# Value products of two key tiles issued as one block in the last two attention stages

**Trace summary.** One profiled execution on the slowest core, in us unless ns is written; L12 is line 12 of the kernel. 1 busy time (PEld: TensorE's weight loads), 2 busy tenths in 40 slices (PEclk: granted clock), 3 DMA queues, 4 the chain that ended last, 5 costly groups with the idle time before them and its releaser, 6 DMA issues.

```text
span 497.0 us, 6253 instructions
## 1 busy us (share of the span) xinstructions
PE 441.1 (89%) x1918; PEld 186.3 (37%) x1918; DVE 378.0 (76%) x639; ACT 286.1 (58%) x512; POOL 227.7 (46%) x226
## 2 busy tenths in 40 slices
PE   8999989898988989899888998988999888888994
PEld 3433533234332214363342423543433342333563
DVE  1788988966679897577897998599858679764285
ACT  3234453454477666744877766556786635677443
POOL 5477896651168994521589775434021011020000
PEclk8999989999989989999999999999999979999998
DMA  6736636333496424024944204230243310000101
GB/s 200 271 115 167 174 115 192 84 67 76 116 246 171 121 60 115 15 70 144 241 125 114 73 2 116 76 75 2 68 103 75 76 54 2 2 0 1 44 1 44
DMA packets 26512, 47.33 MB, mean 95 GB/s; under 512 B 5456, under 2 KB 16368, under 8 KB 26480
## 3 DMA queue, kind: packets, MB, share of 16 engines
q1 hardware_dynamic: 24512, 44.05, 33.2%
q10 hardware_dynamic: 1968, 2.88, 2.3%
HBM read 35.19 MB, written 9.96 MB: 91 GB/s over the span
## 4 chain that ended last, share of the span: by engine, by line
PE 56%; DVE 25%; ACT 8%; issue 6%; POOL 2%; ACTq 1%; DMA 0%; DVEq 0%; POOLq 0%
PE bank L658 16%; DVE MX L1665 11%; PE bank L672 10%; PE bank L733 8%; PE bank L719 6%; PE bank L710 6%; ACT PT L1235 3%; PE bank L823 3%; PE bank L690 2%; DVE W L1563 2%; DVE W L1808 1%; DVE st L1536 1%; DVE den L1685 1%; PE bank L950 1%; POOL W L1993 1%
## 5 line engine op out<-in xcount | busy, mean ns | idle before, releaser
L1665 DVE TENSOR_REDUCE MX<-bank 128x1 f32<-128x512 f32 x256 | 166.0, 682 | 70.1 <-PE bank L710 67.0
L1235 ACT ACTIVATE PT<-bank 128x512 f32<-128x512 f32 x256 | 144.8, 597 | 89.8 <-PE bank L719 84.9
L710 PE MATMUL bank<-KS,QS 96*128 96x512 bf16 x240 | 88.6, 387 | 26.5 <-DVE MX L1665 25.2
L719 PE MATMUL bank<-QS,KS 99*128 99x512 bf16 x256 | 95.7, 387 | 9.6 <-ACT PT L1235 8.1
L733 PE MATMUL bank<-PT,Vs 128*32 128x512 f32 x512 | 70.0, 620 | 4.0 <-ACT PT L1235 4.0
L1993 POOL TENSOR_TENSOR W<-qT,W 128x512 f32<-128x512 f32 x48 | 62.2, 1300 | 23.6 <-DVE W L1563 10.7
L719 PEld LDWEIGHTS bank<-QS,KS 99*128 99x128 bf16 x256 | 24.2, 97 | 99.4 <-issue 56.3
L710 PEld LDWEIGHTS bank<-KS,QS 96*128 96x128 bf16 x240 | 23.4, 98 | 73.5 <-DVE MX L1665 47.5
L1982 POOL TENSOR_TENSOR W<-kT,W 128x512 f32<-128x512 f32 x32 | 42.6, 1331 | 6.7 <-ACT kT L1082 6.7
L1563 DVE TENSOR_TENSOR_SCAN W<-bank,W 128x512 f32<-128x512 f32 x32 | 38.8, 1213 | 0.2 <-ACT bank L1097 0.2
L1808 DVE TENSOR_TENSOR_SCAN W<-bank,W 128x512 f32<-128x512 f32 x32 | 37.9, 1208 | 0.2 <-POOL W L2040 0.2
(11 more groups left out here) (229 smaller groups left out, 718.8 us busy)
## 6 DMA issues: line engine op xcount, KB each, us to landing
W<-v_rows SPq DMA_DIRECT2D x20, 512.0 KB, 9.3
k_parts<-parts SPq DMA_DIRECT2D x24, 128.0 KB, 2.3
KS<-k_parts SPq DMA_DIRECT2D x16, 192.0 KB, 3.5
q_parts<-parts SPq DMA_DIRECT2D x24, 128.0 KB, 2.4
QS<-q_parts SPq DMA_DIRECT2D x16, 192.0 KB, 3.5
cT<-in_cT SPq DMA_DIRECT2D x4, 512.0 KB, 4.4
xtok<-in_x SPq DMA_DIRECT2D x4, 512.0 KB, 10.4
W<-v_rows ACTq DMA_DIRECT2D x4, 512.0 KB, 5.8
```

The source lines that it names most:

```text
L710: pe.matmul(bank(n, b)[:, :], QS[0:NS, h, i * P:(i + 1) * P], KS[0:NS, h, :], start=True, stop=True).then_inc(filled(n, b), 1)
L719: pe.matmul(bank(name, b)[:, :], KS[0:NR, h, kt * P:(kt + 1) * P], QS[0:NR, h, :], start=True, stop=True).then_inc(filled(name, b), 1)
L1235: act.activation(PT[:, n % 2, j, :], bank(name, b)[:, :], ACT.Exp).then_inc(emptied(name, b), 1)
L1665: dve.tensor_reduce(MX[:, NT * h + i:NT * h + i + 1], bank(n, b)[:, :], AX.X, ALU.max).then_inc(emptied(n, b), 1)
```

**Starting point.**

- median of 3 runs (lowest, highest): 497.14 us (496.88, 497.94)
- profiled execution, the time from its first to its last instruction (its span): 497.0 us
- busy over the span: PE 441.1, DVE 378.0, ACT 286.1, POOL 227.7 us
- PE busy, 310 to 390 us (mostly stage 2): 73.8 of 80 us
- PE busy, 400 to 470 us (mostly stage 3): 61.2 of 70 us
- granted TensorE clock, 300 to 400 us; 400 to 410; 410 to 490: 1.00; 0.66; 1.00
- chain that ended last, by engine: PE 56%, DVE 25%, ACT 8%, issue 6%

**Computes.**

```python
Q = (decoder_input @ W_q).reshape(B, Sd, HEADS, HEAD_DIM)
K = (encoder_output @ W_k).reshape(B, Se, HEADS, HEAD_DIM)
V = (encoder_output @ W_v).reshape(B, Se, HEADS, HEAD_DIM)
scores = jnp.einsum('bqhd,bkhd->bhqk', Q, K) / jnp.sqrt(jnp.float32(HEAD_DIM))
attn = jax.nn.softmax(scores, axis=-1)
out = jnp.einsum('bhqk,bkhd->bqhd', attn, V).reshape(B, Sd, E)
return out @ W_o + b_o
```

**Patch.** In the stages of the last two batches the value rows of slots n - 2 and n - 1 are issued one behind the other in the second quarter of each even slot n from 2 to 14; the rows of slots 14 and 15 stand where they stood. The exponentials of the slots with n % 4 of 2 and 3 go to two further buffers, which are the first eight tiles of `W`, and those with n % 4 of 0 and 1 to `PT` as before. The first such write waits until the recurrence's last sums are done (`r_done`), and a buffer is waited for four slots back instead of two.

```diff
+        PW = W[:, 0:2 * NT, :].rearrange("p (a t) n -> p a t n", t=NT)
...
+        def weights(b, n):
+
+            return PW[:, n % 2] if b >= B - 2 and n % 4 > 1 else PT[:, n % 2]
...
-                    ins = pe.matmul(bank(f"pv{g}")[32 * j:32 * j + 32, :], Vs[:, kt, 4 * g + j, :], PT[:, n % 2, j, :],
+                    ins = pe.matmul(bank(f"pv{g}")[32 * j:32 * j + 32, :], Vs[:, kt, 4 * g + j, :], weights(b, n)[:, j, :],
                                     start=(kt == 0), stop=(kt == NT - 1))
...
-                        if i == 1 and n >= 1 and b is not None:
+                        if i == 1 and b is not None and b >= B - 2 and 2 <= n < H - 1:
+                            if n % 2 == 0:
+                                value_row(b, n - 2)
+                                value_row(b, n - 1)
+                        elif i == 1 and n >= (1 if b is not None and b < B - 2 else H - 1) and b is not None:
                             value_row(b, n - 1)
...
-                if j == 0:
-                    act.wait_ge(pv_done, FIRST + max(H * b + n - 1, 0))
-                act.activation(PT[:, n % 2, j, :], bank(name, b)[:, :], ACT.Exp).then_inc(emptied(name, b), 1)
+                    buffers = 4 if b == LAST or b == B - 2 and n > 3 else 2
+                    if b == B - 2 and n == 2:
+                        act.wait_ge(r_done, count(RQ, LAST, RQ))
+                    if buffers == 4 or b < B - 2 or n < 2:
+                        act.wait_ge(pv_done, FIRST + max(H * b + n + 1 - buffers, 0))
+                act.activation(weights(b, n)[:, j, :], bank(name, b)[:, :], ACT.Exp).then_inc(emptied(name, b), 1)
```

**Predicted.** TensorE was taken as the nearest limit in the last two attention stages. From 497.1 us, 1.9 for pairing and 0.7 for buffers came off and 0.5 for longer blocks was added: 495.0 us, range 491.5 to 498.2 us.

**Effect.** The kernel now needs 0.73% more time.

The changed kernel took 501.09 us (median of 18 runs), against 497.25 us for the kernel before in as many; the ratio, taken without the two longest runs of the changed kernel (504.74 and 504.08 us), is 1.0073, with a 95% interval from 1.0044 to 1.0102. The change made the kernel 0.7% slower; 495.0 us had been forecast. The profiled execution took 504.74 us, more than the median, so its differences are larger than the typical ones; it spans 502.5 us, and the profile before 497.0 us.

The account below looks back on a forecast made before the run.

Parts of the forecast that it names:

- Two rows together cost 0.23 us less than two apart: Last two attention stages: entering and leaving costs about 0.23 us per value row, paid once per pair; at most 3.2 us saved.
- The new buffers take away the wait for exponentials at odd key tiles, 0.7 of its 4.0 us: Value rows, last two attention stages: TensorE waits 4.0 us for exponentials; the new buffers were to give back 0.7 us.
- 60% of the savings lie on the path, as TensorE is the limit for two thirds of the stretch: Last two attention stages: of at most 3.2 us saved by fourteen pairs, 60% or 1.9 us was counted as shortening the kernel.
- The longer block costs 0.5 us by holding back the other engines: At each pair, a 1.9 us block holds back score and maximum matmuls; 0.5 us charged in all.
- the other side: Long blocks starve ScalarE and VectorE, 0.3 us at each pair; clock fall around 400 us lasts longer: 499 us; slower, chance 0.16.
- the theory of the clock: Experiments' theory, no chance given: a value row taken from a slot paced by maxima leaves a hole; the clock drops behind it.

**Why the prediction was wrong.**

The main cause of the loss is that value rows were taken out of slots in which they cost nothing, above all the first row of the last two stages, and what the hole did to TensorE's clock. With only that row moved from slot 1 to slot 2, in both stages, and every later row left in its place, the kernel took 499.15 us, 1.0083 of the kernel before (1.0054 to 1.0112). With the new buffers and every row in its place it took 496.77 us, 1.0011 (0.9981 to 1.0042), on the same chip. The whole change is at 1.0073. In the profile of the change the granted clock falls to half at 308 us, where it held before, and slot 3 of stage 2 begins 3.0 us late. Of these 3.0 us, 0.85 are the row itself, paid for in slot 2: that much is left in a trace with dummy work in slot 1, in which the clock held. The other 2.1 us come with the fall. The start of stage 3 shows no such loss in the traces, so what the first row costs there is open.

How much of it is the clock: span times (1 - mean clock) is the time for which the clock was withheld, span times mean clock the rest, here as medians of all executions, column by column.

| | withheld, us | the rest, us |
|---|---|---|
| kernel before (35 executions, one chip) | 9.4 | 484.4 |
| buffers alone | 9.9 | 484.1 |
| first row moved | 12.9 | 484.0 |
| whole change | 14.2 | 484.6 |
| whole change, dummy matmuls in slot 1 | 13.5 | 486.1 |
| pairs from slot 4 | 10.1 | 485.9 |
| pairs from slot 8 (another chip) | 10.2 | 485.0 |
| whole change, rows of slots 0 and 4 doubled (that chip) | 10.4 | 487.3 |

On that other chip the kernel before had 9.4 and 484.3 us. For the kernel with the first row moved, all of the difference from buffers alone is in the first column: 3.1 us. For the whole change the rest is level with the kernel before and 4.8 us more are withheld. That is an upper bound on the clock's share, because time in which TensorE idles at half clock is counted too. For the first 18 runs of the kernel before, on which the ratio of 1.0073 rests, no clocks are on record, so its exact share of the 3.8 us stays open.

Point by point:

- "Two rows together cost 0.23 us less than two apart." Right: 1.86 us for two at full clock, against 2.00 us and an entry of 0.09 us.
- "The new buffers take away the wait for exponentials at odd key tiles, 0.7 of its 4.0 us." This term failed. With the buffers alone TensorE still waited 4.0 us at value rows, and the kernel was no faster (1.0011). It fell to 1.4 us only where rows were issued in pairs, in the whole change and also with pairs from slot 8 on alone, and that was no gain: in the whole change the wait for maxima rose from 4.5 to 5.1 us.
- "60% of the savings lie on the path, as TensorE is the limit for two thirds of the stretch." This is the step that failed. A busy share of nine tenths over 80 us says nothing of the slot that a row leaves. Slot 1 is paced by VectorE's maxima: 2.28 us from one maximum tile to the next with the row in it, 2.27 us without it. Taking the row out saved nothing there, and it was paid for in slot 2, where TensorE has no hole. With five dummy matmuls in slot 1, so that the clock held in the traced execution, slot 3 of stage 2 began 0.85 us later than before the change. The row taken out of slot 3 of stage 2 was free as well, at full clock in the trace of the whole change: slot 3 took 5.23 us instead of 5.24, and slot 4, with the pair, 7.60 instead of 6.73. Only from slot 5 on did the slots without a row get shorter, slot 5 by 0.95 us. With pairs only from slot 8 on, where no new fall of the clock shows in the trace, stage 2 still lost 1.1 us by its slot 15, stage 3 gave back 0.7, and the kernel took 1.0054 of the time before (1.0019 to 1.0089). So the pairs bring no net gain at full clock either; where in that kernel the loss lies stays open.
- "The longer block costs 0.5 us by holding back the other engines." As the main cause it falls: two pairs of fourteen, the first of each stage, cost as much as all of them (1.0083), and with the other twelve the kernel took 498.33 us, 1.0027 (0.9991 to 1.0063). As a smaller cost it stays open: the eight last pairs had 1.0054, about what such a cost gives.
- The clock was named only on the other side, as a fall near 400 us that lasts longer, together with 0.3 us at each pair, for 499 us. It did last longer there, until 410 instead of 407 us, but the falls at 308 and at 420 us had not been foreseen. They come where a missing row leaves TensorE with two waits for maxima close together: the first some 0.3 us into the second of two waits of 0.64 and 1.66 us, in slot 1 of stage 2, the second behind waits of 0.59 and 1.26 us, in slot 4 of stage 3, where the row of slot 2 no longer stands in slot 3. Most of these waits (0.65, 0.57 and 1.26 us) stand in the trace of the kernel before and were not read for the clock.

What was measured for the theory of the clock: of the eight traces, the two without a row or other work in slot 1 of stage 2 have the fall there, and the six others do not. The four without the row in slot 3 of stage 3 have the fall in slot 4, and the four with it do not.

What was measured against it: five bf16 matmuls put in the hole of slot 1 brought the time to 1.0095, not down, though the fall at 308 us was gone in the traced execution; the one in slot 4 of stage 3 stayed. With the rows of slots 0 and 4 multiplied a second time in slots 1 and 5, the mean clock rose from 0.972 to 0.979, against 0.982 in the kernel before, but the added work took the gain, and the ratio was 1.0074. No run put a row back a second time in slot 3, the place ahead of the fall in stage 3. With only the first row moved, the trace also has falls at 334 and 457 us, where no row was moved, and the first of them behind a wait with value rows on both sides. So it is shown that moving the first rows alone costs as much as the whole change, and that against the buffers alone this cost lies in time at half clock. It is not shown that no more than idle time decides the clock, filler did not repair it, and the costs of the parts do not add up to that of the whole.

**What to carry to other kernels.**

Before work is moved out of a stretch to save switches, look at what ends that stretch: where another engine paces it, the work there is free, and it can become paid work where it is moved. Look also at what is left: work on TensorE that fills a hole between waits can be what holds its clock. Test such a change one move at a time, since here the first of seven pairs in each stage cost alone as much as all seven. When work is put back as a test, check in the timeline that it stands ahead of the place that it is meant to mend.

**What the runs showed of the hardware.**

- The clock fell at about 307.6 us (estimated from a granted clock of 0.91 in 306 to 308 us), 0.3 us into a wait, with only a wait of 0.64 us and two short matmuls right before it, and a stretch of some 7 us then ran at half clock: four f32 matmuls took 3.62 us instead of 1.88, and a pair of value rows 3.49 to 3.64 us instead of 1.92.
- One kernel's executions differ by 5 to 9.5 us, mostly with how often the clock falls: in the changed kernel from 495.69 us at a mean clock of 0.982 to 504.74 us at 0.962. The traces show it in parts that no change touches, 291.6 to 296.8 us for the same first stages. A single pair of runs would not have shown a difference of 0.7%.
- Where the clock did not interfere, two traces of nearly the same program agree closely: with the buffers alone, every slot of the last two stages starts within 0.2 us of its place in the kernel before.
